# Packed constants on two queues, weights in pieces, and products by quarters and halves

**Profiler page.** How to read it: one execution, slowest core, us unless ns; L and a number is a source line. 1 busy time by engine, 2 the same in 40 slices (tenths; PEclk the granted TensorE clock), 3 DMA queues, 4 the chain that set the end, 5 groups by cost and what they waited for, 6 DMA issues and landing times.

```text
span 200.8 us, 4206 instructions; the slowest of 8 cores (197.9 to 200.8 us)
## 1 busy us (share of the span) xinstructions
PE 168.2 (84%) x1547; PEld 116.6 (58%) x1547; DVE 115.2 (57%) x393; ACT 87.5 (44%) x243; POOL 53.2 (26%) x85
## 2 busy tenths in 40 slices
PE   0235799969989898999999999999598989977891
PEld 0022287758768787888887878888333244333330
DVE  1362788899898989885525221700476027727732
ACT  2071374857868677678445464544200023110000
POOL 0231124487577576662422130000000000000000
PEclk9999999999999999999999999999969995799979
DMA  4987750000000000000000005999999950000003
GB/s 87 252 254 232 206 217 5 0 5 0 0 3 2 0 5 3 2 0 3 0 0 3 0 0 74 263 340 310 321 328 304 336 176 0 3 2 0 3 0 104
DMA packets 11523, 19.29 MB, mean 96 GB/s; under 512 B 1984, under 2 KB 8560, under 8 KB 11120
## 3 DMA queue, kind: packets, MB, share of 16 engines
q1 hardware_dynamic: 11360, 19.04, 31.3%
q10 hardware_dynamic: 144, 0.00, 0.0%
HBM read 18.51 MB, written 0.52 MB: 95 GB/s over the span
## 4 chain that ended last, share of the span: by engine, by line
PE 65%; DVE 14%; issue 7%; DMA 6%; SPq 3%; POOL 2%; ACT 1%; DVEq 0%
PE ps_f L761 28%; PE ps_o L761 12%; PE ps_t L761 6%; DMA wmod_sb<-wmod 6%; PE ps_s L761 6%; PE ps_qk L761 4%; PE ps_v L761 4%; DVE reached L1420 3%; PE ps_t L828 2%; DVE xh L1134 2%; DVE stats L1121 1%; PE ps_f L828 1%; POOL rstd L521 1%; DVE state L1340 1%; DVE flags L1444 1%
## 5 line engine op out<-in xcount | busy, mean ns | idle before, releaser
L624 ACT ACTIVATE ps_f<-ps_f 128x512 f32<-128x512 f32 x32 | 18.7, 586 | 22.4 <-PE ps_f L761 22.4
L761 PE MATMUL ps_f<-h_hi,pat_hi 128*128 128x512 f32 x64 | 25.6, 401 | 0.0
L761 PE MATMUL ps_f<-h_hi,pat_lo 128*128 128x512 f32 x64 | 25.0, 390 | 0.0
L761 PE MATMUL ps_f<-h_lo,pat_hi 128*128 128x512 f32 x64 | 25.0, 390 | 0.0
L761 PE MATMUL ps_t<-filler,ones_b 128*128 128x512 bf16 x62 | 23.2, 464 | 0.5 <-ACT pa L748 0.3
L521 POOL TENSOR_TENSOR rstd<-var_eps,nhalf 128x1 f32<-128x1 f32 x24 | 14.0, 590 | 32.4 <-DVE var_eps L1129 32.4
L761 PEld LDWEIGHTS ps_f<-reached,ones_b 128*128 128x128 bf16 x320 | 10.4, 99 | 18.8 <-DVE reached L1420 16.1
L761 PE MATMUL ps_f<-reached,ones_b 128*128 128x15 bf16 x320 | 12.3, 173 | 5.0 <-DVE reached L1420 4.8
L761 PEld LDWEIGHTS ps_f<-h_hi,pat_lo 128*128 128x128 f32 x64 | 12.0, 188 | 2.6
L761 PEld LDWEIGHTS ps_f<-h_hi,pat_hi 128*128 128x128 f32 x64 | 12.0, 188 | 2.4
L761 PEld LDWEIGHTS ps_f<-h_lo,pat_hi 128*128 128x128 f32 x64 | 12.0, 188 | 2.2
(11 more groups left out here) (206 smaller groups left out, 372.4 us busy)
## 6 DMA issues: line engine op xcount, KB each, us to landing
wp_sb<-wp_t SPq DMA_DIRECT2D x2, 4096.0 KB, 25.2
pat_raw<-pat_t SPq DMA_DIRECT2D x1, 2048.0 KB, 9.4
outpat_sb<-outpat SPq DMA_DIRECT2D x1, 2048.0 KB, 15.6
wmod_sb<-wmod SPq DMA_DIRECT2D x1, 1024.0 KB, 11.6
wout_sb<-wout_t SPq DMA_DIRECT2D x1, 1024.0 KB, 16.7
x_all<-x SPq DMA_DIRECT2D x1, 896.0 KB, 9.2
wmod_sb<-wmod SPq DMA_DIRECT2D x1, 512.0 KB, 6.5
pv_sb<-pv SPq DMA_DIRECT2D x1, 512.0 KB, 14.6
```

The costliest lines, as they stand in the source:

```text
L624: act.activation(ps_f[n % 2][:, :], ps_f[n % 2][:, :], ACT.Gelu, accum_out=acc[:, b, j, half:half + 1]).then_inc(gelu_done, 1)
L761: return pe.matmul(out_ap, lhsT, rhs, start=start, stop=stop, skip_group_check=True)
```

**Old kernel.**

- time, three runs: 203.35, 201.90, 203.27 us; median 203.27 us
- the profiled execution: 202.63 us, span 200.8 us
- spans of the eight cores: 197.9 to 200.8 us
- busy, share of span: PE 84%, weight loads 58%, DVE 57%, ACT 44%, POOL 26%
- the chain that ended last: PE 65%, DVE 14%, issue 7%, DMA 6%

**Task.**

```python
# x (4, 1024, 256) f32; c (4, 256); 16 heads of 16; patterns 2048, process 1024, output 2048
mod = (silu(c) @ wmod).reshape(4, 6, 1, 256)
sa, ca, ga, sb, cb, gb = (mod[:, i] for i in range(6))
ga, gb = (sign(g) * maximum(abs(g), 0.25) for g in (ga, gb))
h = layernorm(x) * (1 + ca) + sa
q, k, v = rope(silu(h @ Wq)), rope(silu(h @ Wk)), h @ Wv        # per head
o = (tril(q @ k.T) @ v) * sigmoid(h @ Wg1 @ Wg2)                # linear attention, gated
x = x + ga * ((layernorm(o) * ln_w + ln_b) @ Wo)
h = layernorm(x) * (1 + cb) + sb
acts = gelu(h @ input_patterns.T).mean(over the 1024 tokens)    # 2048 values
pa = gelu(top_256(acts) @ process_weights.T)                    # 1024 values
agg = softmax(top_128(pa)) @ process_values                     # 128 values
oa = gelu(agg @ output_weights.T)                               # 2048 values
out = x + gb * (top_256(oa) @ output_patterns)                  # one row, added to every token
```

**Patch.** Beginning: nine small constants become two tensors, `first_c` (identity, even/odd and slot masks, cosines, sines) on ScalarE's queue and `later_c` (the rest) on SyncE's; x arrives in pieces of 1, 1, 2 and 4 tiles; the query and key columns of the weights are loaded, cast and split apart from the value and gate columns; the memory of `v_bd` is cleared ahead of the first power; the rest of the modulation goes to four column groups of 256 instead of two of 512. Tail: the process product goes to four groups of 256 columns in one bank, and its values are turned by two transposes instead of eight products; the output product goes to two banks, copied by two engines; the last product and all behind it goes by halves of 128 columns. The filler after the process product is one product instead of two, that after the output product is dropped.

```diff
 # SyncE
-            sp.dma_start(wmod_sb[:, :, 0:FREE], ...).then_inc(wmod_in, 16)
             sp.dma_start(x_all[:, 0:1, :], x_rows[:, 0:1, :]).then_inc(x_first_in, 16)
-            for w in (wq, wk, wv): load                            # w_in
-            sp.dma_start(w_raw[:, :, 3 * E:WCOLS], wg1...)
-            ident, evenodd, slots, cos_sb, sin_sb                  # const_in
-            sp.dma_start(x_all[:, 1:TPB, :], x_rows[:, 1:TPB, :]).then_inc(x_in[0], 16)
+            sp.dma_start(wmod_sb[:, :, 0:FREE], wmod_rows[:, :, 0:FREE]).then_inc(wmod_in, 16)
+            for w in (wq, wk): load                                # wqk_in
+            sp.dma_start(x_all[:, 1:2, :], x_rows[:, 1:2, :]).then_inc(x_in[0], 16)
+            wv, wg1                                                # wvg_in
             sp.dma_start(wmod_sb[:, :, FREE:6 * E], wmod_rows[:, :, FREE:6 * E]).then_inc(wmod_rest_in, 16)
-            three times wg2; ln_sb, tril, diag, selrows, spread, half_mask   # sel_in
+            sp.dma_start(x_all[:, 2:4, :], x_rows[:, 2:4, :]).then_inc(x_in[1], 16)
+            sp.dma_start(later_sb[:], later_c).then_inc(sel_in, 16)
             sp.dma_start(wo_raw[:], ...).then_inc(wo_in, 16)
+            sp.dma_start(x_all[:, 4:NT, :], x_rows[:, 4:NT, :]).then_inc(x_in[2], 16)
 ...
-            for i in range(PIECES_OUT):                            # two tiles, all columns
-                sp.wait_ge(y_ready, i + 1)
-                sp.dma_start(out_rows[:, ts, :], x_all[:, ts, :]).then_inc(stored, 16)
+            for i, cols in enumerate(HALVES):                      # four tiles, 128 columns
+                sp.wait_ge(y_ready, i + 1)
+                sp.dma_start(out_rows[:, :, cols], x_all[:, 0:HALF_TILES, cols]).then_inc(stored, 16)
 # ScalarE
             act.dma_start(cT[:], c_t.rearrange("p (k b) -> p k b", b=B)).then_inc(c_in, 16)
+            act.dma_start(first_sb[:], first_c).then_inc(const_in, 16)
+            act.dma_start(wg2_raw[:], wg2).then_inc(wg2_in, 16)
 ...
-            act.wait_ge(w_in, 16 * 4)
-            act.activation(w_hi[:], w_raw[:], ACT.Copy).then_inc(w_hi_ready, 1)
+            act.wait_ge(wqk_in, 16 * 2)
+            act.activation(w_hi[:, :, 0:QK], w_raw[:, :, 0:QK], ACT.Copy).then_inc(w_hi_ready, 1)
 ...
                         last.then_inc(hT_ready, 1)      # tile 0
+                        act.activation(w_hi[:, :, QK:WCOLS], w_raw[:, :, QK:WCOLS], ACT.Copy)
 # TensorE
                 for k in range(KT):
-                    for c in range(1, MROWS // 32):
-                        last = mm(ps_f[0][32 * c:32 * c + B, :], silu_c[:, k, :], wmod_sb[:, k, c * FREE:(c + 1) * FREE],
+                    for c in range(4):
+                        at = FREE + c * E
+                        last = mm(ps_f[0][32 * c:32 * c + B, 0:E], silu_c[:, k, :], wmod_sb[:, k, at:at + E],
                                   k == 0, k == KT - 1)
 ...
-            for h in range(2):
-                for j in range(JIN):
-                    c = j % 4
-                    last = mm(ps_s[h][32 * c:32 * c + B, :], masked[:, j:j + 1], wp_sb[:, j, h * FREE:(h + 1) * FREE],
-                              j < 4, j >= JIN - 4)
-                last.then_inc(proc_ps, 1)
-            keep_busy(FILL_ROUND)
+            for j in range(JIN):
+                for c in range(4):
+                    last = mm(ps_s[0][32 * c:32 * c + B, 0:E], masked[:, j:j + 1], wp_sb[:, j, c * E:(c + 1) * E],
+                              j == 0, j == JIN - 1)
+            last.then_inc(proc_ps, 1)
+            keep_busy(1)
 ...
-            for j in range(JPROC):
-                last = mm(ps_t[:, j * B:(j + 1) * B], part[:, j * P:(j + 1) * P], fold[:])
+            for k in range(2):
+                last = pe.transpose(ps_t[:, k * P:(k + 1) * P], part[:, k * P:(k + 1) * P], ident)
 ...
-            for c in range(4):
-                last = mm(ps_qk[32 * c:32 * c + B, :], agg[:], wout_sb[:, c * FREE:(c + 1) * FREE])
-            last.then_inc(oa_ps, 1)
-            keep_busy(FILL_ROUND)
-            pe.wait_ge(oa_rows_ready, 1)
-            (four transposes)
+            for h, rows in enumerate((ps_qk, ps_s[1])):
+                for c in range(4):
+                    at = c * FREE + h * E
+                    last = mm(rows[32 * c:32 * c + B, 0:E], agg[:], wout_sb[:, at:at + E])
+                last.then_inc(oa_ps, 1)
+            for h in range(2):
+                pe.wait_ge(oa_rows_ready[h], 1)
+                (two transposes)
 ...
-            for j in range(JOUT):
-                c = j % 4
-                last = mm(ps_o[32 * c:32 * c + B, 0:E], masked[:, j:j + 1], outpat_sb[:, j, :], j < 4, j >= JOUT - 4)
-            last.then_inc(ffn_ps, 1)
-            pe.wait_ge(ffn_ready, 1)
-            mm(ROW_BANKS[b][:, 0:E], selrows[:, b, :], ffn_row[:]).then_inc(row_ps, 1)
+            for rows, cols in zip((ps_o, ps_qk), HALVES):
+                for j in range(JOUT):
+                    c = j % 4
+                    last = mm(rows[32 * c:32 * c + B, 0:P], masked[:, j:j + 1], outpat_sb[:, j, cols], j < 4, j >= JOUT - 4)
+                last.then_inc(ffn_ps, 1)
+            for i, cols in enumerate(HALVES):
+                pe.wait_ge(ffn_ready, i + 1)
+                mm(ps_s[i][:, 0:P], selrows, ffn_row[:, cols]).then_inc(row_ps, 1)
 # VectorE and GpSimd follow: w_lo in the same two pieces, the addition to x by column halves,
 # the gelu of the output product behind its transposes instead of ahead of them
```

More of the change, by code:

```diff
@@ L53 @@
 WCOLS = 3 * E + HD
-ATTN_KIB = 133
+ATTN_KIB = 127
 DIGIT = 4
@@ L61 @@
 PAT_STEPS = range(4, 10)
+X_PIECES = (1, 2, 4)
 HALF_ROUNDS = HALF // DIGIT
-MROWS = 96
+FIRST = P + 4 + 2 * TPB * HD
+LATER = 2 * KT + CH + 3 * P + 2
 FILL_ROUND = 2
@@ L108, in adaln_program @@
         x_all = sb("x_all", [P, NT, E])
-        ident = sb("ident", [P, P])
-        selrows = sb("selrows", [P, B, P])
-        spread = sb("spread", [P, P])
         gb_rows = sb("gb_rows", [P, E])
         nhalf = sb("nhalf", [P, 1])
-        half_mask = sb("half_mask", [P, 2])
+        first_sb = sb("first_sb", [P, FIRST])
+        ident = first_sb[:, 0:P]
+        evenodd = first_sb[:, P:P + 2]
+        slots = first_sb[:, P + 2:P + 4]
+        cos_sb = first_sb[:, P + 4:P + 4 + TPB * HD].rearrange("p (c d) -> p c d", d=HD)
+        sin_sb = first_sb[:, P + 4 + TPB * HD:FIRST].rearrange("p (c d) -> p c d", d=HD)
+        later_sb = sb("later_sb", [P, LATER])
+        ln_sb = later_sb[:, 0:2 * KT].rearrange("p (i k) -> p i k", i=2)
+        tril = later_sb[:, 2 * KT:2 * KT + CH]
+        diag = later_sb[:, 2 * KT + CH:2 * KT + CH + P]
+        selrows = later_sb[:, 2 * KT + CH + P:2 * KT + CH + 2 * P]
+        spread = later_sb[:, 2 * KT + CH + 2 * P:2 * KT + CH + 3 * P]
+        half_mask = later_sb[:, LATER - 2:LATER]
         acc = sb("acc", [P, B, JIN, 2])
@@ L179, in adaln_program @@
         mod_first = place("mod_first", [P, P])
[L180 to L184, removed]
+        mod_rows = place("mod_rows", [P, E])
+        gate_step = place("gate_step", [P, E])
+        gate_sign = place("gate_sign", [P, E])
+        gate_mag = place("gate_mag", [P, E])
+        gate_rows = place("gate_rows", [P, E])
         xh = place("xh", [P, 2, E])
@@ L266, in adaln_program @@
         ps_f = [bank("ps_f0"), bank("ps_f1")]
-        x_in = [sem(f"x_in{b}") for b in range(B)]
+        x_in = [sem(f"x_in{i}") for i in range(3)]
         x_first_in = sem("x_first_in")
@@ L276, in adaln_program @@
         sel_in = sem("sel_in")
-        w_in = sem("w_in")
+        wqk_in = sem("wqk_in")
+        wvg_in = sem("wvg_in")
         wo_in = sem("wo_in")
@@ L471, in _ @@
-            sp.dma_start(selrows[:], selrows_c.rearrange("p (b m) -> p b m", b=B)).then_inc(sel_in, 16)
-            sp.dma_start(spread[:], spread_c).then_inc(sel_in, 16)
-            sp.dma_start(half_mask[:], half_c).then_inc(sel_in, 16)
+            for i, w in enumerate((wq, wk)):
+                sp.dma_start(w_raw[:, :, i * E:(i + 1) * E], w.rearrange("(k p) n -> p k n", p=P)).then_inc(wqk_in, 16)
+            sp.dma_start(x_all[:, 1:2, :], x_rows[:, 1:2, :]).then_inc(x_in[0], 16)
+            sp.dma_start(w_raw[:, :, 2 * E:3 * E], wv.rearrange("(k p) n -> p k n", p=P)).then_inc(wvg_in, 16)
@@ L653, in _ @@
                     last.then_inc(hT_ready, 1)
+                    if t == 0:
+                        act.wait_ge(wvg_in, 16 * 2)
+                        act.activation(w_hi[:, :, QK:WCOLS], w_raw[:, :, QK:WCOLS], ACT.Copy).then_inc(w_hi_ready, 1)
                 t = tiles(step, 6)
@@ L741, in _ @@
                     act.activation(pat_hi[:, :, cols], pat_raw[:, :, cols], ACT.Copy).then_inc(pat_hi_ready, 1)
-            act.wait_ge(proc_ps, 2)
-            act.activation(part[:, 0:FREE], ps_s[0][:, :], ACT.Copy).then_inc(part_ready[0], 1)
+            act.wait_ge(proc_ps, 1)
+            act.activation(part[:], ps_s[0][:, 0:E], ACT.Copy).then_inc(part_ready, 1)
```

(74 more changed lines are left out.)

121 lines of the change are left out of this document (46 added, 75 removed).

**Effect.** The edit saved 3.2% of the run time.

The kernel became faster: a median of 197.12 us over four runs (194.83 to 198.10) against 203.31 us over four runs of the kernel before; the ratio is 0.968, with a 95% interval of 0.961 to 0.975. The profiled execution took 197.09 us, its span 195.2 us; the cores lie between 190.8 and 195.2 us.

The account below looks back on a forecast made before the run. The first 23 us were taken as bound by load order, with TensorE waiting for the rest of the modulation weights. 203.3 - 5 (start) - 1.5 (process product) - 0.4 (output product) = 196.4, put at 196.8 us; range 194.0 to 199.8 us.

Parts of the forecast that it names:

- 1.9 for the tail: Tail: process product 1.5 us net, output product's activation 0.4 us, last product net zero.
- The beginning hangs on the load order: First 23 us: TensorE, in order, waits for the 1 MB rest of the modulation weights; everything later hangs behind that product.
- About 5 us at the start: Beginning: earlier load, first cast in two pieces and modulation in four column quarters together gain about 5 us, on the chain.
- The load was to land near 15.5 us: Rest of modulation weights: about 2.8 MB instead of 3.5 ahead of its end, some 3 to 4 us earlier.
- and not become the new wait: First query/key product: weights cast in two pieces move it up about 3 us, so it does not become the wait.
- The product of 3.57 us was to become 1.8: Rest of the modulation: four column quarters instead of two of four shorten its product from 3.57 us to about 1.8.
- The process product, 1.5 us: Tail: halved copy, two transposes for eight fold products, perhaps 0.3 us more for twice the instructions; 1.5 us net gain.
- the way to be slower: Selections: short tail products and fewer fillers let TensorE's clock fall, about 206 us; slower by over 1% has chance 0.02.
- The output product, 0.4 us: Tail: the output product's 0.61 us activation is split over two engines, gaining 0.4 us.
- net zero: Last product in halves: 2.6 us against 1.88; shorter row product and multiply give that back.

**Why the prediction came out right, and where two of its terms did not.**

**The main cause.** The change gained 6.2 us (203.31 to 197.12 us) in two independent places. With the new beginning alone the kernel took 198.98 us, 4.1 us less than the 203.08 us of the kernel before beside it; with the new tail alone 200.35 us, 2.7 us less. In the traces, averaged over eight cores, the rest of the modulation product ends 3.0 us earlier and the way from the sums of the activations to the store is 3.9 us shorter. The prediction, 196.8 us, had 5 us for the beginning and 1.9 for the tail. One term was too large and others too small; that the errors nearly cancelled in the total was luck.

**The beginning hangs on the load order: right.** The prediction said that TensorE, which works in order, waits behind its first query/key product for the 1 MB rest of the modulation weights, and that everything later hangs behind that. With this load issued last of those of the beginning and nothing else changed, the product that needs it started 4.1 us later and the kernel took 200.58 instead of 197.12 us. In all eight kernels that were run the time from that product's end to the sums was 120.1 to 121.6 us, while the ends lay 4.8 us apart: nothing in between was seen to absorb a delay.

**"About 5 us at the start": wrong in size.** The traces show 3.0 us; the time of the kernel with the new beginning alone says 4.1 (3.1 to 5.3). The 5 us had two parts, about 3 us for an earlier start of the rest of the modulation product and 1.8 us for its length. Three steps were too large:

- The load was to land near 15.5 us, 3 to 4 us earlier. The working gives less: 0.7 MB at 230 to 250 GB/s are 2.8 to 3.0 us, so about 16.3 us (and the load had stood behind twelve others, not eleven). It landed at 16.02 us on the slowest core. On average over the cores it landed at 18.35 us before and 15.95 us after, 2.4 us earlier; the 19.26 us of the slowest core before, from which the prediction counted, were the latest landing of the eight.
- The first query/key product was to move up about 3 us "and not become the new wait". It moved up 1.8 us (14.68 to 12.89 us on average), and on four of eight cores the modulation product then waited for no load but followed right behind it. The cast of the query and key weights is shorter (1.06 instead of 1.51 us) and so is their split (1.23 instead of 1.78 us), but the cast hardly began earlier: at 10.23 instead of 10.62 us on average, and on the slowest core at 11.32 instead of 10.16 us. Before, it waited until all the weights were there, though the key weights had landed at 7.77 us on average; after, it waited for the key weights alone, and they landed at 10.20 us. Moving the query and key loads ahead of the first modulation columns did not help: then those columns landed at 10.42 us on the slowest core, held VectorE up, and the first product started at 13.69 us on average. The start needs both. They share the bandwidth with 242 KB of constants and gate weights that now come over ScalarE's queue at the same time. The Trainium skill, page "DMA: Bandwidth & Descriptors", section "Issuing engines are not separate DMA queues", says that loads issued by different engines run on the same 16 DMA engines and interleave, so that a second queue saves only the time to issue. The trace agrees: in the first two fortieths of the span the kernel after moved 82 and 260 GB/s, the kernel before 87 and 252. An estimate from these rates: 242 KB at 250 GB/s are 1.0 us, so the second queue accounts for less than half of the 2.4 us by which the key weights land later. The rest is open; no run here took the constants off that queue alone.
- The product of 3.57 us was to become 1.8, a gain of 1.8 us. It became 1.8, but 3.57 us was the slowest core's. Over the eight cores it had been 1.88 to 3.58 us, 2.69 on average, and 0.87 us were gained. Why the same product took 1.88 us on one core and 3.58 on another is open: the granted clock reads 1.00 over it on all of them.

The page before showed one core, the slowest, and on it the wait (2.10 us) was the longest of all and the product (3.57 us) within 0.01 us of it. Two other cores of the same execution (timeline, PE, cores 1 and 3) had no wait at all, which would stand in brackets at the end of the row, and a shorter product:

```profile
18.53 3.29 PE L761 MATMUL ps_f<-wmod_sb,silu_c 128*1 128x512 f32 x8
...
18.58 2.31 PE L761 MATMUL ps_f<-wmod_sb,silu_c 128*1 128x512 f32 x8
```

**The process product, 1.5 us: right, 1.84 us,** since the doubled instructions cost 0.04 us where 0.3 had been allowed. With the old process product, its two copies and its eight fold products put back alone, the way from the product to the maximum of its values took 10.11 us again instead of 8.28.

**The clock: the prediction had it as the way to be slower, and it went the other way.** Fewer fillers were to let TensorE's clock fall in the selections. In the second selection it rose: on the slowest cores a granted clock of 0.70 before and 1.00 after, 11.44 us and 10.15 us, 0.93 us less on average. Of these, 0.36 us are there between cores at full clock too (10.52 against 10.16 us): a time in which VectorE waits for nothing that the profile shows, gone in every kernel with the new beginning, its cause open. The remaining 0.57 us are the clock: at the lower one the fillers outlast VectorE's part of a round. What TensorE did before the selection differs: two fillers and eight products with one column each, against one filler and two transposes. Over the three kernels with the old process part the clock was below 1.00 in this selection on 17 of 24 cores, over the five with the new part on none of 40. The Trainium skill, page "TensorE: Matmul & The Clock Gate", section "Part 1: The HAM clock gate", describes the same two levels, 1.2 and 2.4 GHz; the trace agrees, with a pair of fillers at 1.01 to 1.06 us or 0.59 us.

A fall was also seen behind the output product, whose fillers were dropped: two of the eight cores of the kernel after fell there (granted clock 0.68 over 5.1 us on core 3). That dropping the fillers did it is not shown. In the kernel before, with its fillers, core 0 fell at the same place, and over all runs it was 7 of 48 cores without these fillers and 1 of 16 with them; two kernels without them had none in 16.

**The output product, 0.4 us: right where the clock stayed.** From the aggregated value to the third selection it is 2.87 us before and 2.50 us after on cores at full clock. Where the clock fell it is 3.81 us on one core before, 3.57 and 3.24 us on two after, so that on average 0.27 us are left (2.99 to 2.72 us).

**The last product, "net zero": wrong, 0.81 us gained.** Its price was taken from a group of eight products of 128 columns, 0.66 us, as 82 ns each, so 2.6 us for 32. It took 1.92 us, 60 ns each: the first sixteen 1.05 us, the second sixteen, right behind them, 0.87. From eight products (0.66 us) to sixteen (1.05 us) a further one costs 49 ns, and about 0.27 us are left for the start and end of a group (an estimate from these two rows); dividing by eight put that on every product. All that the shorter row product (0.43 instead of 0.71 us) and the hidden multiplication gave back was therefore net gain.

**What to carry to other kernels.**

A gain read from the slowest core's rows tends to be too large: look at the same wait and product on all cores first, because the core that came last is the one where they happened to be long. When a wait for a load is removed, price what will end last in its place with the landing times that the new order gives, not with the old ones shifted. The unit price of a short instruction is taken from a long group of them. And where a chain through TensorE with tiny products in it is replaced, look at the granted clock of what follows, too.

**What the runs showed of the hardware.**

Eight products of one column each, with two fillers ahead of them, were followed by a mean granted clock of 0.69 to 0.85 over the next 10 to 11 us on 17 of 24 cores; two transposes with one filler in their place by 1.00 on 40 of 40. Fewer filler products went together with a higher clock there. What does it, the products' form, the number of fillers, or the process product in two banks with its two copies, which always changed with them, was not separated.

Twice as many column-packed products of half the width cost 0.04 us: 64 of 256 columns in four column groups took 7.13 us, 32 of 512 columns 7.09 us; 32 of 128 columns took 1.92 us, 16 of 256 columns 1.88 us.
